# GpSimd's one-operation tensor_scalars become double operations, and the linear layers ahead of the attention run in a new order

**Trace summary.** One profiled execution on the slowest core, in us unless ns is written; L12 is line 12 of the kernel. 1 busy time (PEld: TensorE's weight loads), 2 busy tenths in 40 slices (PEclk: granted clock), 3 DMA queues, 4 the chain that ended last, 5 costly groups with the idle time before them and its releaser, 6 DMA issues.

```text
span 1229.6 us, 22271 instructions
## 1 busy us (share of the span) xinstructions
PE 1192.1 (97%) x6848; PEld 1034.5 (84%) x6848; DVE 969.8 (79%) x2011; ACT 831.8 (68%) x2257; POOL 581.5 (47%) x667
## 2 busy tenths in 40 slices
PE   6987899999999999999999999999999999999997
PEld 4766788888888888888888888888888888888885
DVE  5874478888888888888888888888888888888885
ACT  3225677777777777777777777777777776776772
POOL 5998434444444444444444444444444444443330
PEclk9998999999999999999999999999999999999998
DMA  8567888733333333333333333334333334333310
GB/s 305 204 208 233 232 266 275 226 91 88 108 108 95 104 81 99 108 104 94 98 81 108 107 98 101 84 96 108 107 92 106 77 103 108 101 87 89 84 52 26
DMA packets 209720, 151.87 MB, mean 124 GB/s; under 512 B 139833, under 2 KB 179002, under 8 KB 207554
## 3 DMA queue, kind: packets, MB, share of 16 engines
q1 hardware_dynamic: 42514, 114.52, 28.9%
q10 hardware_dynamic: 166768, 34.88, 13.7%
q0 software_dynamic: 320, 1.05, 0.2%
HBM read 144.11 MB, written 39.86 MB: 150 GB/s over the span
## 4 chain that ended last, share of the span: by engine, by line
PE 90%; POOL 5%; DVE 2%; ACT 1%; issue 1%; DMA 1%; ACTq 0%; DVEq 0%; POOLq 0%
PE pt L979 11%; PE sc L813 6%; PE sc L814 6%; PE sc L815 6%; PE py L813 6%; PE py L815 6%; PE py L814 6%; PE po L813 6%; PE po L815 5%; PE po L814 5%; PE pq L815 5%; PE pq L813 5%; PE pq L814 5%; PE pkv L813 2%; PE pkv L815 2%; PE pkv L814 2%
## 5 line engine op out<-in xcount | busy, mean ns | idle before, releaser
L505 ACT ACTIVATE ph<-pt 128x512 fp32r<-128x512 f32 x320 | 190.2, 595 | 117.4 <-PE py L815 83.5
L1114 DVE TENSOR_TENSOR pl<-pt,ph 128x512 fp32r<-128x512 f32 x320 | 218.7, 683 | 43.3 <-ACT ph L505 43.3
L1389 DVE SCALAR_TENSOR_TENSOR acc<-po,inv_total,acc 128x512 f32<-128x512 f32 x256 | 191.3, 747 | 7.0 <-PE po L815 6.4
L813 PE MATMUL sc<-kh,qh 128*128 128x320 f32 x512 | 163.7, 320 | 3.5 <-DVE ql L1114 2.3
L416 POOL TENSOR_SCALAR k_mean<-sums 128x1 f32<-128x1 f32 x64 | 12.2, 190 | 322.9 <-ACT squares L610 322.8
L814 PE MATMUL sc<-kl,qh 128*128 128x320 f32 x512 | 158.6, 310 | 0.0
L815 PE MATMUL sc<-kh,ql 128*128 128x320 f32 x512 | 158.1, 309 | 0.0
L1314 DVE CUSTOM_DVE_ANT_0 probs<-sc,mask_u 128x640 f32<-128x640 f32 x128 | 104.7, 818 | 60.5 <-PE sc L815 60.5
L1314 DVE CUSTOM_DVE_ANT_0 w_first<-sc,mask_u 128x640 f32<-128x640 f32 x128 | 104.8, 819 | 57.2 <-PE sc L815 57.2
L437 POOL TENSOR_TENSOR w_first<-w_first 128x512 f32<-128x512 f32 x64 | 82.8, 1294 | 81.4 <-DVE w_first L1330 81.4
L657 ACT ACTIVATE w_first<-w_first,shift,q_scale 128x640 f32<-128x640 f32 x128 | 118.2, 924 | 4.3
(11 more groups left out here) (258 smaller groups left out, 3331.7 us busy)
## 6 DMA issues: line engine op xcount, KB each, us to landing
kv_batch<-in_pages SPq DMA_DIRECT2D x128, 256.0 KB, 3.8
x_unit<-x_parts SPq DMA_DIRECT2D x62, 512.0 KB, 4.3
w_raw_u<-in_w_units SPq DMA_DIRECT2D x56, 320.0 KB, 4.7
k_raw<-kv_batch ACTq DMA_DIRECT2D x64, 256.0 KB, 3.5
v_raw<-kv_batch ACTq DMA_DIRECT2D x64, 256.0 KB, 2.7
mask_u<-mask_rows SPq DMA_DIRECT2D x64, 256.0 KB, 3.3
x_parts<-parts SPq DMA_DIRECT2D x6, 512.0 KB, 4.9
w_first<-in_w_units SPq DMA_DIRECT2D x1, 2560.0 KB, 9.1
```

Source lines behind the costliest of these rows:

```text
L505: return act.activation(dst, src, ACT.Copy, **kw)
L813: pe.matmul(bank, hi, mhi, start=first, stop=False)
L1114: return dve.tensor_tensor(dst, src, hi, ALU.subtract)
L1389: dve.scalar_tensor_tensor(out=acc[:, u % B, :], in0=po[:, :], scalar=inv_total[:, u % 2, h:h + 1], in1=acc[:, u % B, :], op0=ALU.mult, op ...
```

**Timings so far.**

| what | value |
|---|---|
| median of 3 runs | 1230.92 us (1230.68 to 1231.44) |
| time of the profiled execution | 1231.31 us |
| its span | 1229.6 us |
| mean granted TensorE clock | 0.989 of full speed |
| busy: PE, DVE, ACT, POOL | 1192.1, 969.8, 831.8, 581.5 us |

**Computes.**

```
x += x @ W0.T + b0 + per-batch LoRA (rank 16)
x += x @ W1.T + b1 + 2 * per-batch LoRA (rank 16)

# third layer: a weight snapped to 8 codes
delta      = (lora_B @ lora_A) * 0.5
cb         = codebook / max(|codebook|)
scale      = exp(scale_log)                      # per row and group of 128 columns
normalized = (weight + delta) / scale
idx        = searchsorted((cb[:-1] + cb[1:]) / 2, normalized)
w          = (cb[idx] - normalized) + normalized
x += x @ (w * scale + delta).T

# fourth layer: attention, 32 query heads on 8 key heads, head size 128
q, k, v = x @ Wq.T, x @ Wk.T, x @ Wv.T;  RMS norm and rope on q and k
keys    = 512 rows of a paged cache + 128 new ones, masked by length
x += softmax(q k / sqrt(128)) v @ Wo.T
```

**Modification.** The product that VectorE made of each indicator and its jump is now the second operation of GpSimd's tensor_scalar; VectorE only adds. In the rope angles the subtraction of MAGIC moves into the multiplications by -PI_1, -PI_2, -PI_3 as a first operation, so that one instruction goes and three have two operations; the negation in `rope_tables` gets a second operation, a multiplication by 1. The loads of `la`, `lbt` and `slog` move from ScalarE's queue to GpSimd's. The calls of the layers ahead of the attention are put in another order on GpSimd, ScalarE, TensorE and VectorE, and the loads of the ids and of the codebook come later in SyncE's queue. The loop over the attention's units is unchanged.

```diff
@@ sync
-                if c == 0:
+                if c == 1:
                     sp.dma_start(ids_i[:, 0, :], ids0.partition_broadcast(P)).then_inc(S["ld_ids"], 16)
                     sp.dma_start(ids_i[:, 1, :], ids1.partition_broadcast(P)).then_inc(S["ld_ids"], 16)
-                if c == 1:
+                if c == 3:
                     sp.dma_start(cb_raw[:, :], codebook.partition_broadcast(P)).then_inc(S["ld_cb"], 16)
@@ gpsimd, angles and rope_tables
                 link(pool.tensor_scalar(turn[:, :, :], ang[:, :, :], 1.0 / TWO_PI, MAGIC, ALU.mult, ALU.add))
-                link(pool.tensor_scalar(turn[:, :, :], turn[:, :, :], MAGIC, None, ALU.subtract))
                 for part in (PI_1, PI_2, PI_3):
-                    link(pool.tensor_scalar(cosv[:, :, :], turn[:, :, :], -part, None, ALU.mult))
+                    link(pool.tensor_scalar(cosv[:, :, :], turn[:, :, :], MAGIC, -part, ALU.subtract, ALU.mult))
                     link(pool.tensor_tensor(ang[:, :, :], ang[:, :, :], cosv[:, :, :], ALU.add))
...
-                link(pool.tensor_scalar(nws[:, :, 0, :], nw[:, :, 1, :], -1.0, None, ALU.mult))
+                link(pool.tensor_scalar(nws[:, :, 0, :], nw[:, :, 1, :], -1.0, 1.0, ALU.mult, ALU.mult))
@@ gpsimd, thresholds
-                    pool.tensor_scalar(over[k % 2][:, t, :], w2n[:, k, :], thr[:, t:t + 1], None, ALU.is_gt)\
+                    pool.tensor_scalar(over[k % 2][:, t, :], w2n[:, k, :], thr[:, t:t + 1], jump[:, t:t + 1],
+                                       ALU.is_gt, ALU.mult)\
                         .then_inc(S["over_done"], 1)
@@ gpsimd, calls
+            pool.dma_start(la[:, :], lora_a).then_inc(S["ld_lora"], 16)
+            pool.dma_start(lbt[:, :], lora_b_t).then_inc(S["ld_lora"], 16)
+            pool.dma_start(slog[:, :], scale_log).then_inc(S["ld_slog"], 16)
...
+            scales()
             adapter_rows(0)
-            scales()
             adapter_rows(1)
             normalise(0)
+            thresholds(0)
             normalise(1)
-            thresholds(0)
+            thresholds(1)
             angles()
             normalise(2)
-            thresholds(1)
+            thresholds(2)
             normalise(3)
-            thresholds(2)
             thresholds(3)
             rope_tables()
@@ scalar, calls (the first of them)
-            act.dma_start(slog[:, :], scale_log).then_inc(S["ld_slog"], 16)
-            act.dma_start(la[:, :], lora_a).then_inc(S["ld_lora"], 16)
-            act.dma_start(lbt[:, :], lora_b_t).then_inc(S["ld_lora"], 16)
             w0_in_high(0)
             x_high(0)
             w0_in_high(1)
+            x_high(1)
+            x_high(2)
             w0_in_high(2)
             w0_in_high(3)
-            x_high(1)
-            x_high(2)
-            x_high(3)
...
@@ tensor, calls (the first and the last of them)
             first_chunks(0)
             lora_delta(0)
             lora_delta(1)
+            first_chunks(1)
             lora_delta(2)
+            first_chunks(2)
             lora_delta(3)
-            first_chunks(1)
-            first_chunks(2)
             first_chunks(3)
+            chunk(1, 0)
             adapters(0)
-            chunk(1, 0)
+            chunk(1, 1)
             hidden(0)
             hidden(1)
...
             project_kv(0)
             project_q(0, 0, C)
+            chunk(5, 0)
+            turn_k(0)
             turn_rows(0)
             turn_rows(1)
-            chunk(5, 0)
             chunk(5, 1)
-            turn_k(0)
@@ vector, sum_jumps
-                    dve.tensor_scalar(code, over[k % 2][:, 0, :], jump[:, 0:1], cb[:, 0:1], ALU.mult, ALU.add)\
+                    dve.tensor_scalar(code, over[k % 2][:, 0, :], cb[:, 0:1], None, ALU.add)\
                         .then_inc(S["coded"], 1)
...
-                    dve.scalar_tensor_tensor(out=code, in0=over[k % 2][:, t, :], scalar=jump[:, t:t + 1], in1=code,
-                                             op0=ALU.mult, op1=ALU.add).then_inc(S["coded"], 1)
+                    dve.tensor_tensor(code, over[k % 2][:, t, :], code, ALU.add).then_inc(S["coded"], 1)
@@ vector, calls (a part: rows_low and the sums of codes trade places, scales_known comes after w1's first low parts)
...
+            w1_low(0)
+            w1_eye(3)
+            scales_known()
+            w1_low(1)
+            hidden_mask(0)
+            hidden_low(0)
+            w1_low(2)
+            hidden_mask(1)
+            hidden_low(1)
+            w1_low(3)
+            rows_low(0, 0)
+            rows_low(0, 1)
+            rows_low(0, 2)
             sum_jumps(0, 0, 4)
...
```

More of the change, by code:

```diff
@@ L699, in _ @@
             w0_in_high(1)
+            x_high(1)
+            x_high(2)
             w0_in_high(2)
             w0_in_high(3)
-            x_high(1)
-            x_high(2)
-            x_high(3)
             delta_half(0)
             delta_half(1)
+            x1_high(0)
+            x_high(3)
+            x1_high(1)
             delta_half(2)
-            x1_high(0)
-            x1_high(1)
             x1_high(2)
+            x1_high(3)
             delta_half(3)
-            x1_high(3)
+            adapter_b_high(0)
+            adapter_a_high(0)
             w1_high(0)
-            adapter_a_high(0)
-            adapter_b_high(0)
+            w1_high(1)
+            w1_high(2)
+            w1_high(3)
             hidden_high(0)
-            w1_high(1)
-            adapter_b_high(1)
+            hidden_high(1)
             rows_high(0, 0)
             rows_high(0, 1)
-            hidden_high(1)
-            w1_high(2)
             adapter_a_high(1)
@@ L725, in _ @@
             rows_high(0, 3)
-            w1_high(3)
+            adapter_b_high(1)
             rows_high(1, 0)
@@ L729, in _ @@
             rows_high(1, 2)
+            rows_high(1, 3)
             hidden_high(2)
-            rows_high(1, 3)
             hidden_high(3)
+            rows_high(2, 0)
             weff_high(0)
-            rows_high(2, 0)
+            sines()
             rows_high(2, 1)
-            sines()
             weff_high(1)
@@ L739, in _ @@
             rows_high(2, 3)
+            weff_high(2)
             rows_high(3, 0)
-            weff_high(2)
             rows_high(3, 1)
@@ L747, in _ @@
             weff_high(3)
-            first_keys()
             w0_high(2)
             first_high(0)
+            first_high(1)
             w0_high(3)
-            first_high(1)
-            first_high(2)
+            first_keys()
             w0_high(4)
             w0_high(5)
+            w0_high(6)
+            first_high(2)
             first_high(3)
             last_high(0, 0)
-            w0_high(6)
             last_high(0, 1)
             last_high(0, 2)
-            v_load(0)
             k_squares(0)
+            last_high(0, 3)
             v_new_high(0)
-            last_high(0, 3)
-            rows_out(0)
-            rows_out(1)
             q_squares(0)
             k_high(0)
+            rows_out(0)
             new_k_high(0)
+            rows_out(1)
+            rows_out(2)
             q_high(0)
+            v_load(0)
+            rows_out(3)
             k_load(1)
-            rows_out(2)
-            rows_out(3)
             for j in range(0, PERIODS):
@@ L1028, in _ @@
             adapter(0, 3)
+            adapter(1, 0)
             adapters(1)
-            chunk(1, 1)
+            adapter(1, 1)
             chunk(1, 2)
+            adapter(1, 2)
             chunk(1, 3)
-            adapter(1, 0)
-            adapter(1, 1)
-            adapter(1, 2)
             adapter(1, 3)
@@ L1039, in _ @@
             chunk(2, 1)
+            hidden(3)
+            chunk(2, 2)
             adapter(2, 0)
+            weff(0)
             adapter(2, 1)
-            chunk(2, 2)
-            hidden(3)
+            adapter(2, 2)
             chunk(2, 3)
-            weff(0)
-            adapter(2, 2)
             adapter(2, 3)
             chunk(3, 0)
+            weff(1)
             chunk(3, 1)
-            weff(1)
+            adapter(3, 0)
             chunk(3, 2)
-            adapter(3, 0)
             chunk(3, 3)
             adapter(3, 1)
+            weff(2)
             adapter(3, 2)
-            weff(2)
             adapter(3, 3)
@@ L1392, in _ @@
             w0_eye(0)
+            x_low(0)
             w0_in_low(0)
             w0_eye(1)
-            x_low(0)
+            w0_in_low(1)
             w0_eye(2)
-            w0_in_low(1)
+            adapter_rows()
             w0_eye(3)
+            x_low(1)
+            x_low(2)
             w0_in_low(2)
[L1400 to L1403, removed]
+            x_low(3)
             x1_low(0)
@@ L1406, in _ @@
             x1_low(2)
-            x_low(2)
             x1_low(3)
-            scales_known()
-            x_low(3)
-            mask_values()
+            w0_in_low(3)
+            codes()
             w1_eye(0)
@@ L1414, in _ @@
             w1_eye(1)
-            sum_jumps(0, 0, 4)
[L1416 to L1421, removed]
```

(39 more changed lines are left out.)

**Outcome.** Slower: a run takes 2.0% more time than it did.

The changed kernel took 1254.42 us in the median of 4 runs (1253.77 to 1258.7) against 1230.8 us before: 1.0196 times the time before, 95% interval 1.0183 to 1.0209. It is 23.6 us slower.

What follows compares the result with a forecast made beforehand. GpSimd's chain bounds the stage before the steady units; TensorE regains 4.35, 6.34 less about 1.3, slow clock 2.5 and about 1.4, earlier start 1 to 2: about 15 us, less 1 to 2 for SyncE, giving 1217 us (1211 to 1226).

Steps and rivals of the forecast that it cites:

- some 25 us shorter: GpSimd's chain before the first projection: done some 25 us earlier, far more than TensorE can use.
- The angles: Rope angles on GpSimd: double operations in the short form give back 2 + 3 x 1.06 = 5 us.
- a comparison with a product takes the short form: The 28 indicators on GpSimd: if the two-operation comparison is short, they give back about 28 x 1.0 = 28 us.
- that rival: Ahead of attention: comparison stays slow, VectorE's row work waits behind sums, TensorE stops longer; about 1235 us; any slowdown 0.04.
- the later scales: Start of GpSimd's chain: `scales_known` comes later, which may delay it by some 7 us.
- TensorE's idle time: First 150 us: stops of 4.35 and 6.34 us less about 1.3, with slow clock and earlier start, about 15 us gained.
- GpSimd's chain sets the end of this stage: Ahead of the steady units: the first projection needs weights' low parts still being made on GpSimd from 105.67 us.
- the limit of about 15 us on what TensorE can use: Before the steady units: TensorE's idle time, slow clock and earlier start cap the gain at about 15 us.
- The deduction for SyncE's page copies: SyncE's queue: 1 to 2 us taken off, as page copies do not shrink and first mask and x loads wait behind.

**Why the prediction was wrong.**

**The main cause.** The changed kernel is 23.6 us slower because GpSimd's chain, which ends in the low parts of the first weights and so sets the first projection, became 23.4 us longer instead of some 25 us shorter. Two things did it. The 28 indicators that carry a product took 58.1 us in all instead of 44.3 (+13.8 us), and the new order let GpSimd start on the first block of the third layer's weight at 33.2 us instead of 22.1 (+11.1 us), since it waited for a reciprocal on VectorE. The angles gave back 1.1 us and the rest 0.4. With the product on GpSimd as the only edit the kernel before took 1244.03 us, 12.8 us more. With the reciprocal made earlier the changed kernel took 1249.36 us, 5.1 us less; with the old indicators as well, 1234.87 us. In the seven kernels compared here the first projection starts 7.2 to 7.3 us after GpSimd begins the low parts of the first weights, and TensorE has been idle for 3.8 to 9.1 us by then.

**The step that failed: that a comparison with a product takes the short form.** The prediction knew two lengths of a 128x512 tensor_scalar on GpSimd, 1.63 to 1.68 us with one operation and 0.62 us with two, and took the number of operations for the reason. It credited 28 x 1.0 us. Its row with two operations was of mult/add alone. Measured side by side at the end of the kernel, mult/add, mult/mult, add/mult and min/max took 0.61 to 0.64 us; is_gt/mult, subtract/mult and mult/subtract took 1.93 to 1.94, longer than one operation, 1.50. Among these forms it is the pair that decides, not the number of operations. The prediction had written the condition down (the 28 us come "if the comparison with its product takes the short form too"), had no row for it, and still gave a faster kernel a chance of 0.93.

**The price of that rival was too low.** The prediction put the case of a slow comparison at about 1235 us, by longer stops of TensorE before its chunks. It held the indicators at their old length there, where each became 0.49 us longer on the chain that it had itself named as the one that sets the end. The 13.8 us of all 28 and its own 7 us for the later scales would have come to about 1252.

**The angles.** 5 us were credited, 1.1 came. The removed instruction gave its 2.0 us, but subtract/mult took 1.93 us where the single mult had taken 1.68. Written as add/mult with -MAGIC the same three took 0.62 to 0.94 us, and the kernel before with that alone took 1228.86 us, 0.9981 times its time (0.997 to 0.9992).

**The later scales.** The prediction let the later reciprocal of the scales delay GpSimd's chain by some 7 us. The direction was right and the size too small: it was 11.1 us. Moving the reciprocal forward again did not return all of it, since the indicators then waited 5.7 us for the codebook's jumps, which the new order also makes later (26.7 us instead of 17.9), and the first seven took 17.37 us instead of 14.88.

**TensorE's idle time.** Its stop before the first projection was to shrink from 6.34 us to 1.3; it grew to 7.39, and TensorE also stood 15.0, 6.5 and 5.0 us at other places, each behind a VectorE instruction queued after sums that waited for indicators. These stops did happen as the prediction's rival had them, but they did not set the end of the stage, since TensorE then waited for GpSimd once more. After the stop of 15 us the granted clock was 0.50 from 95.88 to 100 us, the lower of its two levels, 1.2 GHz.

**What was right.** GpSimd's chain sets the end of this stage. With the comparison left out and mult/mult in its place (0.77 us each) the changed kernel took 1217.85 us. That this is close to the 1217 of the prediction is in part luck. The prediction had GpSimd 25 us earlier, more than TensorE could use, and added up TensorE's idle time. In this kernel GpSimd was 12.2 us earlier (the indicators gave 21.8 us, the late start on the first block took 10.7 back), the first projection came 12.1 us earlier, and TensorE still waited 3.82 us for it; so the limit of about 15 us on what TensorE can use was not reached and stays untested. The deduction for SyncE's page copies was not needed: the first mask was then issued at 103.58 us instead of 110.91, and from the first projection to the end it took 1215.5 - 100.77 = 1114.7 us, against 1116.7 before.

Across these seven kernels the first projection's start tells the time. The profiled spans less that start are 1116.7 us (before), 1115.8 (changed), 1113.9 (the product alone), 1117.4 (changed, reciprocal earlier), 1116.9 (that with the old indicators), 1114.7 (mult/mult in place of the comparison) and 1115.3 (the angles alone, as add/mult).

**What to carry to other kernels.**

Cost a fused instruction from a row with the same pair of operations, not from one with the same number; where no row has it, measure the pair before the credit goes into a sum, and price the case in which it is slower at the full count on the same chain. When a side engine's chain sets a stage, read every call that its first link waits for in the new order: here one reciprocal of 0.23 us, queued behind other work, held the chain for 11 us, and making it earlier gave back 5.1 us of the time, as the next wait stood behind it. A subtraction of a constant can be written as an addition of its negative, which made the double operation three times shorter here.

**What the runs showed of the hardware.**

- GpSimd's tensor_scalar on 128x512 float32 was short or long by its operations. Short: mult/add, mult/mult, add/mult, min/max with constants 0.61 to 0.64 us, mult/add and mult/mult with operands per partition 0.77 us. Long: mult, add, subtract or is_gt alone 1.50 us, and subtract/mult, mult/subtract, is_gt/mult 1.93 to 2.08 us. A second operation made the instruction shorter in the first case and longer in the second. The Trainium skill's "GPSIMD Engine Reference" (section 3.1, Elementwise) gives as best case about 1.8 cycles per element for a tight loop without data-dependent branching, 769 ns measured for 512 elements. The two pairs with operands per partition took 767 and 768 ns, which agrees; the short pairs with constants took 0.61 to 0.64 us, below it, and there the measurement decides.
- GpSimd ran slower in stretches where VectorE had instructions that read two SBUF tiles. Seven indicators with their product took 17.37 us where VectorE worked on the splits of w1 and the hidden values, and 14.41 us where it mostly added into PSUM; the old form took 12.32 and 10.80. The same page of the Trainium skill (section 1, Specifications) says that GpSimd shares its SBUF interfaces with VectorE and names instructions with two SBUF inputs as one source of contention. The two stretches agree with it; one indicator beside two such instructions kept its 2.07 us, and no run changed this overlap alone.
